# Four edits to the order of work in a cross-attention and FFN kernel: first weight shift, sigmoid table, second batch's statistics, warming transposes

### What is the reference?

```python
query = ctx @ Wq.T + bq ;  key = ctx @ Wk.T + bk          # 512 x 128
attention = softmax(query @ key.T, axis=-1)                # 512 x 512
x = x + layernorm(x) @ attention.T
h = layernorm(x)
gate = silu((h @ fp8(gate_w)) * gate_scale)                # 512 x 1536
up = (h @ fp8(up_w)) * up_scale
x = x + ((gate * up) @ fp8(down_w)) * down_scale
```

### What does the change do?

`shift_weights(0)` on ScalarE goes from ahead of batch 0's four `copy_attnT` to behind them. Behind the `hT_hi` copies of batch 0, ScalarE runs a Silu on a tile of 128 x 4 that nobody reads; `shift_weights(14)`, which stood before the first product, goes behind product 0. VectorE takes batch 1's statistics in products 6 and 7 (counted from 0) in place of 9 and 10, and ScalarE its layernorm in products 8 and 9 in place of 10 and 11. `WARM_UP` is 12 in place of 16.

```diff
-WARM_UP = 16
+WARM_UP = 12
...
-                at = [9, 2, 2, None][b]
+                at = [6, 2, 2, None][b]
...
-            shift_weights(0)
 
             for b in range(NB - 1):
                 t = 3 * b
                 for k in range(NT):
                     copy_attnT(b, k)
+                if b == 0:
+                    shift_weights(0)
                 shift_weights(t + 1)
                 shift_weights(t + 2)
...
             for k in range(KT):
                 copy_hT_hi(0, k, t_bank[k])
+
+            act.wait_ge(spare_done, 1)
+            nc.scalar.activation(spare[:], minus_half[:], ACT.Silu).then_inc(spare_done, 1)
             shift_weights(13)
-            shift_weights(14)
...
-                norm_at = [10, 5, 5, None][b]
+                norm_at = [8, 5, 5, None][b]
...
-                    if b == 0 and n in (2, 3, 5):
-                        shift_weights({2: 15, 3: 16, 5: 17}[n])
+                    if b == 0 and n in (0, 2, 3, 5):
+                        shift_weights({0: 14, 2: 15, 3: 16, 5: 17}[n])
```

### What does the profiler show before the change?

The page is one execution under the profiler, slowest core; times in us unless marked ns, Lnnn a source line. Parts: engine busy times, 40 slices in busy tenths (PEclk is TensorE's granted clock), DMA queues, the critical chain, the costliest instruction groups (busy, mean ns, idle before and its releaser), DMA issues.

```text
span 377.1 us, 4316 instructions
## 1 busy us (share of the span) xinstructions
PE 361.1 (96%) x1489; PEld 199.4 (53%) x1489; DVE 201.9 (54%) x319; ACT 162.3 (43%) x251; POOL 106.4 (28%) x85
## 2 busy tenths in 40 slices
PE   8969999999989999979999999999999999999994
PEld 5534544545445555546555555655555565555553
DVE  0769977799975654445464322646442263332235
ACT  2557371747445432243465734446642232522220
POOL 0020202011000000013935544573581039950003
PEclk9989999999999999998999999999999999999998
DMA  7994361613300000000000000000000002500002
GB/s 244 427 413 155 109 271 56 224 56 91 131 0 2 1 0 0 0 0 0 2 0 0 0 0 0 1 3 1 0 0 0 0 0 111 197 28 0 0 0 111
DMA packets 7788, 24.81 MB, mean 66 GB/s; under 512 B 992, under 2 KB 1248, under 8 KB 6752
## 3 DMA queue, kind: packets, MB, share of 16 engines
q1 hardware_dynamic: 7632, 24.40, 17.5%
q10 hardware_dynamic: 144, 0.26, 0.2%
HBM read 20.46 MB, written 4.19 MB: 65 GB/s over the span
## 4 chain that ended last, share of the span: by engine, by line
PE 82%; DVE 12%; ACT 3%; issue 2%; POOL 1%; DVEq 0%; POOLq 0%
PE bank L784 21%; PE bank L785 21%; PE bank L793 11%; PE bank L794 11%; PE bank L741 9%; PE bank L717 3%; PE bank L707 3%; DVE raw L361 2%; PE bank L722 2%; DVE part L325 1%; DVE magic L354 1%; DVE x_all L394 1%; PE bank L747 1%; DVE part L331 1%; PE bank L729 1%
## 5 line engine op out<-in xcount | busy, mean ns | idle before, releaser
L475 DVE SCALAR_TENSOR_TENSOR attn<-bank,scales,attn 128x512 f32<-128x512 f32 x48 | 36.0, 751 | 107.5 <-PE bank L785 97.3
L793 PE MATMUL bank<-down_q,f_hi 128*128 (+1 forms) x188 | 82.7, 440 | 1.7 <-DVE f_lo L480 1.7
L794 PE MATMUL bank<-down_q,f_lo 128*128 (+1 forms) x188 | 74.3, 395 | 0.0
L784 PE MATMUL bank<-hT_hi,gate_q 128*128 128x512 f16 x192 | 73.2, 381 | 0.8 <-DVE magic L544 0.8
L785 PE MATMUL bank<-hT_lo,gate_q 128*128 128x512 f16 x192 | 72.8, 379 | 0.0
L784 PE MATMUL bank<-hT_hi,up_q 128*128 128x512 f16 x192 | 72.8, 379 | 0.0
L785 PE MATMUL bank<-hT_lo,up_q 128*128 128x512 f16 x192 | 72.8, 379 | 0.0
L672 ACT ACTIVATE f_hi<-attn 128x512 fp32r<-128x512 f32 x47 | 29.7, 632 | 83.8 <-DVE attn L475 83.8
L741 PE MATMUL bank<-attnT,xT 128*128 128x512 f32 x128 | 58.7, 609 | 3.6 <-ACT attnT L584 3.0
L669 ACT ACTIVATE attn<-bank,scales 128x512 f32<-128x512 f32 x48 | 32.8, 683 | 57.9 <-PE bank L785 57.9
L255 POOL TENSOR_TENSOR magic<-magic,raw 128x1024 f32<-128x1024 f32 x18 | 43.0, 2386 | 41.4 <-ACT raw L579 41.1
(11 more groups left out here) (69 smaller groups left out, 349.5 us busy)
## 6 DMA issues: line engine op xcount, KB each, us to landing
raw<-in_w_all SPq DMA_DIRECT2D x18, 512.0 KB, 5.4
x_all<-in_x_rows SPq DMA_DIRECT2D x4, 1024.0 KB, 10.8
xT<-in_x_cols SPq DMA_DIRECT2D x4, 1024.0 KB, 7.7
out_x<-x_all SPq DMA_DIRECT2D x12, 256.0 KB, 2.0
ctxT<-in_ctx_cols SPq DMA_DIRECT2D x7, 256.0 KB, 5.8
out_x<-y SPq DMA_DIRECT2D x4, 256.0 KB, 2.1
ctxT<-in_ctx_cols ACTq DMA_DIRECT2D x1, 256.0 KB, 3.7
wT<-in_wqk SPq DMA_DIRECT2D x2, 128.0 KB, 3.5
```

Of the source, the lines that this page charges most:

```text
L475: nc.vector.scalar_tensor_tensor(fused[:, q, :], gu_bank[q][1][:], col(scales, j * 2 + (IT + q)), silu[:, q, :], ALU.mult, ALU.mult).then_ ...
L784: mm(dst[:], lhsT, hT_hi[:, k, :], start=(k == 0), stop=False)
L793: mm(acc_bank[l][:], hi[:, l * P:(l + 1) * P], rhs, start=start, stop=False)
L794: t = mm(acc_bank[l][:], lo[:, l * P:(l + 1) * P], rhs, start=False, stop=stop)
```

### How long did it take before?

| | us |
|---|---|
| median of 3 runs (lowest, highest) | 379.84 (379.51, 380.24) |
| the profiled execution's own time | 378.87 |
| its span, first to last instruction | 377.1 |
| TensorE busy | 361.1 (96%) |
| VectorE busy | 201.9 (54%) |
| ScalarE busy | 162.3 (43%) |
| GpSimd busy | 106.4 (28%) |

### Did it help?

Change in run time: -3.3%.

The changed kernel took 366.84 us (median of 4 runs, 366.60 to 367.89) against 379.67 before (4 runs, 379.09 to 380.24): a ratio of 0.9667, with a 95% interval of 0.9643 to 0.9691. It is 11.7 to 13.6 us faster; the sum ahead of the result had 11.3, and 368.0 as the time. One later execution of the kernel before took 1329.42 us, far from all others, and is left out of every figure. The profiled execution took 366.60 us with a span of 364.8, 12.3 less than the 377.1 before.

A forecast was written before the change was run, and what follows sets the result against it. TensorE, busy almost throughout, was taken as the bound; its removable waits and slow stretches summed as 4.82 + 1.33 + 4.78 + 0.37 = 11.3 us, giving 368.0 us. Own range 366.6 to 369.4 (70%), wider range 366.4 to 371.8.

The forecast's parts named there:

- the sum: Whole kernel: gains of 4.82, 1.33, 4.78 and 0.37 us add to 11.3 us, with no overlap.
- the three long waits of TensorE: Before layernorm transposes (3.4 us), a mix (3.0) and the first down product (1.7): first two go, third shrinks to 0.4.
- Part 1: Batch 0 attention: first weight shift behind the copies removes the 3.05 us gap and 1.77 us slow mix, 4.82 us.
- Part 2: Ahead of the first Silu: sigmoid table loaded early, shift 14 behind product 0; 1.33 us, bounds 0 to 1.73.
- Part 3: Second batch's statistics and layernorm earlier: removes 3.40 us wait and 1.38 us of slow transposes, 4.78 us.
- Part 4: Kernel start: four fewer warming transposes start the first projection 0.75 us sooner, at half speed; gives 0.37 us.
- The half clock: TensorE behind the two long gaps: first instructions run at 1.2 GHz, costing 1.77 us (mix) and 1.38 us (transposes).
- the half clock as a property of one execution: Rival: slow stretches behind gaps occur only in the profiled execution; gain 8.15 us, time 371.7 us; 8%.
- Warming that raises nothing: Rival at kernel start: clock rise follows the first projection, so fewer transposes give 0.75 us; time 367.6 us; 5%.
- A later rise with 12 transposes: Rival at kernel start: twelve raise the clock later than sixteen; gain 9.5 us, time 370.2 us; 9%.
- a late layernorm: Rival, second batch: VectorE or POOL makes the layernorm late still; gain 6.5 us, time 373.2 us; 4%.
- a clock that stays low: Rival, before the first mix: shortened warming leaves TensorE at half speed, 13.4 us more; time 382 us; 2%.

The follow-up runs named there:

- the additional work: Changed kernel with three more 128 x 1024 additions on VectorE in batch 0 of the attention: 369.00 us, 2.2 more than the changed kernel.
- the factors alone: Kernel before with only the second batch's statistics earlier, ScalarE's layernorm left at products 10 and 11: 375.18 us, 4.6 less.
- the fillers: Kernel before with 24 identity transposes that nobody reads in each of TensorE's gaps of 3.05 and 3.40 us: 376.20 us, 3.6 less.
- part 4 alone: Kernel before with only WARM_UP changed, 12 warming transposes in place of 16: 379.04 us, 0.9 less (0.3 to 1.2).

### Why was the prediction right, and where it was not?

The time lay in the range and the three long waits of TensorE went as said, but the gain, 12.8 us, was 1.2 to 1.5 us larger than the sum. Two thirds of that show from profile to profile (12.28 in place of 11.3), the rest lies in the base from which the sum was counted.

- **Part 1** was put at 4.82 (3.4 to 5.0): 4.98 in the profiles. The copies, the shift at an unchanged time and the direct continuation on VectorE are all in the rows after. That VectorE just fits is right, with the 1.8 us of reserve that the additional work measured.
- **Part 2** was put at 1.33, 1.42 in the profiles. The load hid behind the wait of `shift_weights(13)` as said, and the second product's Silu ended in time. The Trainium skill (ScalarE: Activation LUTs, What ACT_TABLE_LOAD costs) counts a drain with the load, some 2.66 us for a switch; here the load took 1.28 us, and the small Silu started within 0.02 us of its end. Alone the part gave 1.9 (1.5 to 2.7), above the row. None of its six runs has a granted clock under 0.988, where seven of the 17 before have 0.985, so the clock may have a share in this; the runs do not separate it.
- **Part 3** was put at 4.78, 4.95 in the profiles. The two halves of the argument, late factors and a place behind the last product, are apart in the experiment: the factors alone leave a wait of 1.12 us. The text had named the place only in passing; it was worth 1.5 of the 6.1 us.
- **Part 4** rests on a step that failed: that the clock rises at the same moment with 12 transposes as with 16, near 5.95 us. The packed traces' records of the granted clock begin, at full clock, at 5.94 us in the profile before and at 4.45 in that after. (The views show 1.00 ahead of that too, where the pace is half.) The moment also differs among executions of one and the same warm-up: with 16 transposes the energies started between 10.63 and 11.58 us in seven profiles, with 12 between 9.78 and 11.41 in six, the two latest of them with a late context. The means, 11.02 and 10.45, lie 0.57 apart. The profile before was on the early side of those with 16, the profile after is the earliest of those with 12, hence 0.93 us between these two. In the timed runs the part is worth 0.3 us (in the changed kernel) to 0.9 (alone). That the smaller figure is near the 0.37 of the forecast is luck, since its reason does not hold.
- **The half clock** was put at 1.77 + 1.38 us, from one execution. Kept away by work that nobody reads, it gave back 3.6 (3.0 to 4.1), and the second price is between 1.4 and 2.6 in four profiles. With the 16 transposes left as they were, the first three parts gave 12.7 us (12.0 to 13.1) in the timed runs, where the sum has 10.9 for them. So the timed gain is larger than forecast in these parts, and not in the fourth.
- **The base.** I went half-way between the profiled execution and the median. The profiled one, 378.87, was at the lower end of its kernel: in 17 later runs the times went from 378.84 to 380.26, with a median of 379.9. In the result it lies 0.80 below the median before, the one after only 0.24 below its own; the 0.56 between them make the 12.28 of the profiles the 12.8 of the medians. From the median the sum says 368.5; that the forecast was 0.5 us nearer to the time owes nothing to the argument.

Put together from the runs: gaps between starts of 3.21 + 3.57 + 1.42 = 8.2 us, 3.6 for the clock, 0.3 for the warming, 12.1 of the 12.8 measured (11.7 to 13.6). One thing stays open: the first three parts alone add up to 13.8 us, together they gave 12.7. Each of the figures is uncertain by some 0.6 us, so this may be no more than that; if the parts share something, it may be the clock, since that differs from one execution to the next.

Of the rivals, the half clock as a property of one execution fell by the fillers, though its remark that a gap of 3 us need not lower the clock came true in one profile. Warming that raises nothing fell by the kernel without it. A later rise with 12 transposes does occur in single executions, both times with a late context, but not in the median. Nothing came of a late layernorm or a clock that stays low.

### What carries over to other kernels?

Ahead of a wait of the bounding engine, look in the waiting queue for a step that does not belong to the chain: here a weight shift, a table load and a statistic stood in front of what TensorE needed, and moving them cost nothing, because each had time until its own use or could not have run sooner anyway. Count such a gap twice where TensorE runs slowly behind it, and take that second price from several executions; if the gap cannot be closed, transposes in it that nobody reads (24 here) give back the clock. A sum drawn from one profile is to be set against the place of that execution among the timed runs.

### What did the runs show of the hardware?

Two equal gaps need not cost the same: behind 3.05 us of idle the mix took 5.37 us in the profile before and 3.67 in that of part 4 alone, and behind 3.4 us it took 5.01 us in the one and 6.23 in the other to get through the transposes and the down products to the next gate. Gaps of 1.73 and 1.12 us were followed by no slow stretch. Transposes count: 24 of them in a gap held the 2.4 GHz level, and without any ahead of the projections, these took 7.66 us in place of 5.63 to 5.88 in the four profiles with 12 in which the first started by 4.39 us.
